# A fused decoder layer: when the second half of the cross-attention queries, the values and the mixed keys are made

**Profiler page.** The page is one execution under the profiler, slowest core; times in us unless marked ns, Lnnn a source line. Parts: engine busy times, 40 slices in busy tenths (PEclk is TensorE's granted clock), DMA queues, the critical chain, the costliest instruction groups (busy, mean ns, idle before and its releaser), DMA issues.

```text
span 210.0 us, 4604 instructions; the slowest of 8 cores (208.6 to 210.0 us)
## 1 busy us (share of the span) xinstructions
PE 197.6 (94%) x1520; PEld 155.3 (74%) x1520; DVE 159.4 (76%) x406; ACT 137.7 (66%) x414; POOL 128.3 (61%) x217
## 2 busy tenths in 40 slices
PE   8998999999999999999999989879999999989884
PEld 8976467765887688778778858676788876868773
DVE  2169967999789635877837698655979979799995
ACT  2102276485557856888857789996798796666660
POOL 1227487589778735845862787939699777107400
PEclk9999999999999999999999999999999999999999
DMA  5873861467113379200000039100000000000002
GB/s 158 190 254 101 228 160 41 102 182 196 26 41 89 75 144 280 56 5 0 3 0 0 3 69 291 48 2 0 3 0 3 2 0 3 0 0 2 3 0 100
DMA packets 13063, 15.01 MB, mean 71 GB/s; under 512 B 2672, under 2 KB 9584, under 8 KB 13040
## 3 DMA queue, kind: packets, MB, share of 16 engines
q1 hardware_dynamic: 12848, 14.46, 26.2%
q10 hardware_dynamic: 192, 0.26, 0.4%
HBM read 10.00 MB, written 0.52 MB: 50 GB/s over the span
## 4 chain that ended last, share of the span: by engine, by line
PE 69%; DVE 16%; ACT 6%; POOL 4%; issue 3%; DVEq 0%; POOLq 0%; ACTq 0%
PE turned L732 5%; PE turned L1324 5%; PE score L718 4%; PE y L748 4%; PE out_bank L638 4%; PE turned L806 4%; PE out_bank L683 4%; PE pair L683 4%; PE out_bank L640 3%; PE out_bank L639 3%; POOL x_prob L999 2%; DVE f_act_out L1801 2%; PE y L1340 2%; PE pair L718 2%; PE pair L1231 2%
## 5 line engine op out<-in xcount | busy, mean ns | idle before, releaser
L999 POOL TENSOR_SCALAR x_prob<-x_prob,x_rden 128x256 f32<-128x256 f32 x64 | 31.9, 511 | 14.0 <-DVE x_rden L1188 14.0
L383 POOL TENSOR_TENSOR s_rotated<-s_straight,s_crossed 128x512 f32<-128x512 f32 x16 | 20.9, 1304 | 16.4 <-DVE s_crossed L544 16.2
L397 POOL TENSOR_SCALAR s_prob<-s_prob,s_rden 128x128 f32<-128x128 f32 x32 | 19.9, 620 | 13.5 <-DVE s_rden L579 13.3
L1096 ACT ACTIVATE x_prob<-score,x_nmax 128x256 f32<-128x256 f32 x44 | 20.9, 492 | 4.4 <-DVE x_nmax L1183 4.4
L1324 PE MATMUL turned<-ident,x_prob 128*128 128x128 f32 x128 | 20.3, 283 | 2.0 <-ACT x_prob_t L1089 1.6
L1324 PEld LDWEIGHTS turned<-ident,x_prob 128*128 128x128 f32 x128 | 13.6, 140 | 8.0 <-POOL x_prob L999 3.2
L573 DVE TENSOR_REDUCE s_nmax<-score 128x1 f32<-128x128 f32 (+1 forms) x42 | 12.9, 347 | 5.0 <-PE score L721 4.9
L1183 DVE TENSOR_REDUCE x_nmax<-score 128x2 f32<-128x512 f32 x22 | 14.9, 679 | 1.6 <-PE pair L1308 1.6
L732 PE MATMUL turned<-ident,s_prob 128*128 128x128 f32 x96 | 15.3, 273 | 0.4 <-ACT s_prob_t L453 0.4
L399 POOL TENSOR_SCALAR s_prob<-s_prob,s_rden 128x256 f32<-128x256 f32 x32 | 15.2, 476 | 0.0
L459 ACT ACTIVATE s_prob<-score,s_nmax 128x128 f32<-128x128 f32 x21 | 7.8, 373 | 11.1 <-DVE s_nmax L573 11.1
(11 more groups left out here) (246 smaller groups left out, 682.9 us busy)
## 6 DMA issues: line engine op xcount, KB each, us to landing
s_kq<-s_rotated SPq DMA_DIRECT2D x60, 64.0 KB, 2.1
s_wqk<-a_w_qk SPq DMA_DIRECT2D x8, 256.0 KB, 6.0
f_w_in<-f_w SPq DMA_DIRECT2D x2, 1024.0 KB, 8.9
s_wv<-a_w_v SPq DMA_DIRECT2D x2, 512.0 KB, 7.5
x<-x SPq DMA_DIRECT2D x2, 256.0 KB, 5.5
x<-a_w_o SPq DMA_DIRECT2D x1, 512.0 KB, 7.0
s_stage<-a_w_o SPq DMA_DIRECT2D x1, 512.0 KB, 8.9
x_prob<-c_w_k SPq DMA_DIRECT2D x1, 512.0 KB, 4.9
```

The lines of the kernel that those rows point to most:

```text
L383: nc.gpsimd.tensor_tensor(rotated[:, g % 2, :, n % 2, :], straight[:, n % 2, :, :], crossed[:, n % 2, :, :], ALU.add).then_inc(rotated_don ...
L397: nc.gpsimd.tensor_scalar(pr[:, 0:P], pr[:, 0:P], rden[:, h % 4, 0:1], 1.0, ALU.mult, ALU.mult)
L999: last = nc.gpsimd.tensor_scalar(pr, pr, rden[:, h % 4, q:q + 1], 1.0, ALU.mult, ALU.mult)
L1096: last = nc.scalar.activation(prob[:, t % 4, at], s_bank(b, t)[:, at], ACT.Exp, bias=nmax[:, t % 4, q:q + 1], accum_out=den[:, t % 4, q:q ...
```

**Timings so far.**

| | before |
|---|---|
| time, median of 3 runs | 212.1 us (211.72 to 212.19) |
| time of the profiled execution | 212.2 us |
| its span on the slowest core (core 1) | 210.0 us |
| spans of the 8 cores | 208.6 to 210.0 us |
| TensorE clock granted, every core | 1.0 of full |
| busy on that core: TensorE | 197.6 us (94%) |
| VectorE | 159.4 us (76%) |
| ScalarE | 137.7 us (66%) |
| GpSimd | 128.3 us (61%) |
| chain of work that ended last: TensorE's share | 69% |

**Task.**

```python
# cross attention, 16 heads of 16 channels; x1 is the result of the self attention
xn = layernorm(x1)
Q, K, V = xn @ Wq.T + bq, ctx @ Wk.T + bk, ctx @ Wv.T + bv
attn = softmax(Q @ K.T / 4)            # for each head, 256 x 256
x2 = x1 + (attn @ V) @ Wo.T + bo
# feed-forward: a weight is rounded with one scale for the whole matrix
scale = 1.0 / clip(mean(abs(w)), 1e-5)
```

**Modification.** Nothing is added or removed; instructions move in the engines' lists. The constants say in which step an engine does a part: `K1_MIX` is VectorE's mix of the second half of the keys, `Q1_STEP` TensorE's projection of the second query half, `Q1_HI` ScalarE's copy of it, `Q1_LO` VectorE's remainder, `V_STEP` the projection of the values, `V_COPY` ScalarE's copy of them. In step 1 the scores of heads 2 and 3 come ahead of the projection in TensorE's list. The two small matmuls (two passes each in the trace) that sum the feed-forward weights move ahead of step 15 of the first sequence.

```diff
@@ cross_attention
-    K1_MIX_STEP, Q1_STEP, Q1_HI_STEP, Q1_LO_STEP, V_STEP, V_COPY_STEP = 1, 0, 0, 1, 2, 4
+    K1_MIX_STEP, Q1_STEP, Q1_HI_STEP, Q1_LO_STEP, V_STEP, V_COPY_STEP = 4, 1, 2, 3, 3, 5
@@ decoder_layer, block.tensor
-                    x_step(b, h, b == 0, True, b < LAST)
                     if b == 0 and h == 15:
                         sum_weights()
+                    x_step(b, h, b == 0, True, b < LAST)
                     if b == LAST and h == 12:
```

**Outcome.** The edit cost 1.0% of the run time.

The changed kernel takes 214.64 us (median of 4 executions, 213.76 to 215.24) against 212.14 us before (211.72 to 212.19). The ratio is 1.0101, with a 95% interval of 1.0068 to 1.0135. The prediction was 211.5 us with a range of 210.6 to 212.5 us.

A forecast was written before the change was run, and what follows sets the result against it. TensorE was taken to bound the kernel, its work unchanged. Closing 0.55 + 0.25 = 0.80 us of gaps, less 0.2 us given back, left 0.6 us: 212.1 - 0.6 = 211.5 us, range 210.6 to 212.5 us.

The forecast's parts named there:

- The step that TensorE, full at the first sequence's start, can lose no more there than a wait of a few tenths for head 0's exponentials: First sequence's start, window from 110 us: TensorE busy all 3.00 us, nothing to win, perhaps a few tenths of waiting.
- The step that scores made sooner set the softmax engines ahead there: First sequence's start: scores of heads 2 and 3 come sooner and set the softmax engines ahead; no size given.
- The second sequence's gain: Second sequence's start: most of 0.55 us idle TensorE goes, plus the 0.25 us wait for the mean, together 0.80 us.
- The term of 0.25 us for the sum: Weights' sum made before the scores of step 15: removes the wait for the mean, 0.25 us.
- What comes back: Part of the 0.80 us returns as a wait for GpSimd's division or head 0's exponentials; 0.2 us taken off.
- The way to a slower kernel: Step 3: values' projection waits 0.5 us per sequence for low query half, giving 212.8 us; slower by over 0.2%: chance 0.15.

**Why the prediction was wrong.**

The main cause of the slowdown is that the first sequence got the new steps too. There the projection of the second query half and that of the values had kept TensorE busy while ScalarE made the exponentials that the next scores wait for. With the projections behind those scores TensorE stood idle 1.29 us where it had been busy throughout, and its clock then fell more often. With the first sequence's steps put back alone, and the rest of the change kept, the kernel took 211.4 us, 0.38% faster than before (0.18 to 0.58%), while with them it is 1.01% slower. Of the difference, 1.4%, about 0.7% (1.4 us) is lost to falls of TensorE's clock: with one wait of 1.37 us filled by repeated transposes no clock fell and the ratio went from 1.0101 (1.0068 to 1.0135) to 1.0033 (1.0015 to 1.0051). The other 0.7% is what remains for the idle time and what follows from it.

- **The step that TensorE, full at the first sequence's start, can lose no more there than a wait of a few tenths for head 0's exponentials failed.** That wait came out at 0.28 us. Two further waits were not foreseen: 0.60 us ahead of the scores of heads 4 and 5, and 0.41 us ahead of the first transposes. A stretch in which an engine is busy for 3.00 of 3.00 us was read as one where a move costs nothing. In fact the moved projections were what covered the time that ScalarE takes. In the first sequence ScalarE still works for the self attention, and its list has that one's y ahead of head 2's exponentials; it sat 2.00 us for TensorE's product while the maximum was ready. With head 2's exponentials and the copy of the query half put ahead of that y in ScalarE's list both waits vanished, one of 0.41 us came in their place, and the ratio came down from 1.0101 to 1.0060 (1.0037 to 1.0083).
- **The step that scores made sooner set the softmax engines ahead there held for VectorE and failed for ScalarE.** The maximum of head 2 came over 2 us sooner, its exponentials not at all (114.93 against 114.86 us).
- **The second sequence's gain came, but not as it was added up.** The prediction had 0.55 us of idle time and 0.25 us of the wait for the mean, 0.80 us in all, less 0.2 us given back. TensorE's windows there filled to 3.00 of 3.00 us, and with the new steps in the second sequence alone, and the feed-forward sum moved, 0.8 us was won. The term of 0.25 us for the sum does not stand on its own: with the sum moved and nothing else the ratio was 1.0004 (0.9989 to 1.0019), as the wait for exponentials ahead of the scores of heads 4 and 5 grew from 0.31 to 0.68 us. How much of the 0.8 us it brings beside the other moves, no run separates.
- **What comes back was looked for in the wrong place.** The prediction named GpSimd's division or head 0's exponentials. What came was a wait of 0.83 us of the filler matmuls for the copy of the values, which the change put one step later; with the copy in its old step a 0.2 us wait for the division was left, and the ratio went from 1.0101 to 1.0073 (1.0046 to 1.0099, so the two are not told apart by the times).
- **The way to a slower kernel was not the one named,** a stand of 0.5 us of the values' projection for the low half of the queries in each sequence. The projection did not wait for it in the changed kernel, since TensorE was held up ahead of it. That wait, 0.41 us, showed only once the exponentials had been put first.
- **The clock was left out.** The profile of the kernel before showed full clock on every core, so no price was put on new idle time beyond its own length. In the changed kernel the clock fell to half on 19 of 32 cores, for some 3 us where it was traced, which cost that core 1.43 us. In each of the four executions at least two of the eight cores fell, and the slowest core sets the time.

What stays open: the wait that each fall follows is as long before (1.37 us) as after, and it draws a fall on 3 of 160 cores before, on 2 of 64 with the first sequence put back, and on more than half in the changed kernel. With the first sequence's idle time cut by some 0.6 us the falls stayed (31 of 56). So the falls follow the first sequence's steps, and filling the wait removes them; whether the idle time 20 us ahead or only the later moment of the wait matters was not tried. The moment alone does not sort the cores: with the copy of the values back in its old step, the wait ended at 137.78 and 137.96 us on cores 1 and 7, whose clocks fell, and at 137.83 us on core 5, whose clock did not. Of the 1.66 us by which the first sequence lags, 0.37 us is in no gap that the trace shows. Some 0.2 us of it is slower starts: the second matmul of each moved projection starts 0.22 to 0.23 us behind the first, against 0.11 to 0.12 us in the kernel before. What makes up the rest is open.

**What to carry to other kernels.**

A projection that stands between two dependent steps of a full engine is not in the way; it may be what hides the time of the other engines. Before moving it, ask what the engine will wait for in its place, and follow that through the lists of the other engines, where a ready instruction can stand behind one of another phase that waits for the very engine. A change of step constants acts on every sequence, and the first, with the drain of the phase before in it, is a different case from the others. Where the clock falls behind a wait on some cores, the price of the wait is not its own length: here a wait of 1.37 us cost a core that fell another 1.43 us. Count the falls over all cores and executions, not in one trace.

**What was not expected of the hardware.**

TensorE's granted clock went to 0.50 for some 3 us at a wait of 1.37 us (another, of 0.26 us, stood 1.3 us ahead of it), in a kernel whose TensorE is 94% busy, and it did so on some cores of an execution and not on others that ran the same list. Eight transposes of repeated work in that wait brought the falls from 19 of 32 cores to 0 of 80 and made the kernel 0.7% faster.
